# Where a weight matrix is split into two parts, and which engine takes the subtractions of the expert choice

## The diff under test

Relative attention splits only the first layer's projection weights (4 pieces instead of 24), and GpSimd waits for a group's adjusted queries before it does so. The other 20 pieces are split in local attention, for the next layer, in every fourth step of the first five layers: ScalarE copies the head as the last thing of its step, VectorE subtracts the tail as the last thing of its step, and SyncE's queue stores both two steps later, behind the transfers of that tile's values. ScalarE's fetch of the next layer's weights now waits for these stores. In the choice stage VectorE makes all tails, between a comparison and its count, straight from PSUM for the rows (the second copy of the rows is gone), and GpSimd has no work. In the gather the ring of 0/1 columns has eight places instead of four, the gather of the next pair of experts is cut after four tiles instead of five, and the first scatter columns of a pair are made ahead of the tail of the gathered rows.

```diff
--- before.py
+++ after.py
@@ -370,9 +370,12 @@
 PIECE = 768
 
 
-def projection_places():
-
-    return [(l, cols(c, PIECE)) for l in range(LAYERS) for c in range(3 * INNER // PIECE)]
+PIECES = 4
+
+
+def projection_places(l):
+
+    return [(l, cols(c, PIECE)) for c in range(PIECES)]
 
 
 def mlp(nc, K, name, src, stock, groups, func, nets, gates, fetch=()):
@@ -954,7 +957,6 @@
         shared = two_parts(M, "b1f_shared", [P, 2, per, P])
         scaled = M.sb("b1f_scaled", [P, 3, QW])
         out = two_parts(M, "b1f_out", [P, out_ring, QW])
-        raw_rows = M.sb("b1f_raw_rows", [P, 2, QW])
         count_ps = M.ps("b1f_count_ps", [P, WAYS, EXPERTS1])
         larger_ps = M.ps("b1f_larger_ps", [P, EXPERTS1])
         place_ps = M.ps("b1f_place_ps", [P, TILES, EXPERTS1])
@@ -971,29 +973,6 @@
                     sp.dma_start(to, array).then_inc(S.fetched, 16)
                 sp.wait_ge(S.fetched, 16 * len(fetch))
 
-            @block.gpsimd
-            def _(pool):
-                pool.wait_ge(S.w_headed, 1)
-                pool.tensor_tensor(shared.tail[:], u.raw[:], shared.head[:].bitcast(F32), ALU.subtract) \
-                    .then_inc(S.w_tailed, 1)
-                def tail_rows(n):
-                    pool.wait_ge(S.x_copied, 2 * (n + 1))
-                    pool.tensor_tensor(rows.tail[:, 4 * n:4 * n + 4].rearrange("p t d -> p (t d)"),
-                                       raw_rows[:, n % 2],
-                                       rows.head[:, 4 * n:4 * n + 4].rearrange("p t d -> p (t d)")
-                                       .bitcast(F32), ALU.subtract).then_inc(S.x_tailed, 1)
-                tail_rows(0)
-                for n in range(n_units):
-                    if n % 2 == 0 and n // 2 + 1 < QUARTERS:
-                        tail_rows(n // 2 + 1)
-                    pool.wait_ge(S.headed, n + 1)
-                    if n >= out_ring:
-                        pool.wait_ge(S.y_added, n - out_ring + 1)
-                    pool.tensor_tensor(out.tail[:, n % out_ring], scaled[:, n % 3],
-                                       out.head[:, n % out_ring].bitcast(F32), ALU.subtract) \
-                        .then_inc(S.tailed, 1)
-                pool.wait_ge(S.x_tailed, QUARTERS)
-
             @block.tensor
             def _(pe):
                 def count(r):
@@ -1006,7 +985,7 @@
 
                 def turn_rows(n):
                     if n:
-                        pe.wait_ge(S.x_copied, 2 * n)
+                        pe.wait_ge(S.x_tailed, n)
                     for j in range(4):
                         ins = pe.transpose(turned[:, cols(j, P)], xn[:, cols(4 * n + j, P)], K.ident[:])
                     ins.then_inc(S.x_turned, 1)
@@ -1081,11 +1060,8 @@
                 act.activation(shared.head[:], u.raw[:], ACT.Copy).then_inc(S.w_headed, 1)
                 def copy_rows(n):
                     act.wait_ge(S.x_turned, n + 1)
-                    if n >= 2:
-                        act.wait_ge(S.x_tailed, n - 1)
                     act.activation(rows.head[:, 4 * n:4 * n + 4].rearrange("p t d -> p (t d)"), turned[:],
                                    ACT.Copy).then_inc(S.x_copied, 1)
-                    act.activation(raw_rows[:, n % 2], turned[:], ACT.Copy).then_inc(S.x_copied, 1)
                 copy_rows(0)
                 for n in range(n_units):
                     if n % 2 == 0 and n // 2 + 1 < QUARTERS:
@@ -1109,6 +1085,20 @@
                     dve.scalar_tensor_tensor(out=x[:, cols(i, QW)], in0=y_ps[:, i % 2],
                                              scalar=u.b2[:, 0:1], in1=x[:, cols(i, QW)], op0=ALU.add,
                                              op1=ALU.add).then_inc(S.stored, 1)
+
+                def tail_rows(n):
+                    dve.wait_ge(S.x_copied, n + 1)
+                    dve.tensor_tensor(rows.tail[:, 4 * n:4 * n + 4].rearrange("p t d -> p (t d)"), turned[:],
+                                      rows.head[:, 4 * n:4 * n + 4].rearrange("p t d -> p (t d)")
+                                      .bitcast(F32), ALU.subtract).then_inc(S.x_tailed, 1)
+
+                def tail(n):
+                    dve.wait_ge(S.headed, n + 1)
+                    if n >= out_ring:
+                        dve.wait_ge(S.y_added, n - out_ring + 1)
+                    dve.tensor_tensor(out.tail[:, n % out_ring], scaled[:, n % 3],
+                                      out.head[:, n % out_ring].bitcast(F32), ALU.subtract) \
+                        .then_inc(S.tailed, 1)
 
                 chain(dve.memset(best[:], 2.0 ** -126))
                 for r in range(rounds):
@@ -1123,6 +1113,15 @@
                     dve.tensor_tensor(above[:], probs[:].unsqueeze(2).to_broadcast(
                         [P, TILES, WAYS, EXPERTS1]), tried[:].unsqueeze(1).to_broadcast(
                         [P, TILES, WAYS, EXPERTS1]), ALU.is_ge).then_inc(S.compared, 1)
+                    if r == 0:
+                        dve.wait_ge(S.w_headed, 1)
+                        dve.tensor_tensor(shared.tail[:], u.raw[:], shared.head[:].bitcast(F32),
+                                          ALU.subtract).then_inc(S.w_tailed, 1)
+                    elif r <= QUARTERS:
+                        tail_rows(r - 1)
+                    for n in (2 * (r - 2), 2 * (r - 2) + 1):
+                        if 0 <= n < n_units:
+                            tail(n)
                     if r in (6, 8, 10):
                         store((r - 6) // 2)
                     dve.wait_ge(S.counted, r + 1)
@@ -1151,6 +1150,7 @@
                 dve.tensor_tensor(ranks[:], place_ps[:], kept[:], ALU.add).then_inc(S.rank_ready, 1)
                 dve.wait_ge(S.rank_ready, 1)
                 dve.wait_ge(S.kept_done, 2)
+                dve.wait_ge(S.x_tailed, QUARTERS)
                 dve.wait_ge(S.stored, QUARTERS)
 
 
@@ -1174,8 +1174,8 @@
     per = HIDDEN1 // P
     duos = EXPERTS1 // 2
     chunks = SLOTS1 // P
-    s_ring, t_ring = 4, scatter.shape[1]
-    turned_at = 5
+    s_ring, t_ring = 8, scatter.shape[1]
+    turned_at = 4
     pass_tiles = 4 * 2 * chunks
     with ExitStack() as ctx:
         M = Memory(nc, ctx)
@@ -1475,13 +1475,13 @@
                 weight_tails(1)
                 selections(0, 12, TILES)
                 for p in range(duos):
+                    if p:
+                        spreads(p - 1, 0)
                     dve.wait_ge(S.gathered, TILES * (p + 1))
                     dve.wait_ge(S.got_headed, p + 1)
                     dve.tensor_tensor(got.tail[:].rearrange("p e s -> p (e s)"), got_ps[:],
                                       got.head[:].rearrange("p e s -> p (e s)").bitcast(F32),
                                       ALU.subtract).then_inc(S.got_tailed, 1)
-                    if p:
-                        spreads(p - 1, 0)
                     scores(p)
                     if p:
                         spreads(p - 1, 1)
@@ -1493,11 +1493,11 @@
                         spreads(p - 1, 3)
                     if p + 1 < duos:
                         weight_tails(2 * p + 2)
-                        selections(p + 1, 0, turned_at + 1)
+                        selections(p + 1, 0, s_ring)
                     make_rows(2 * p)
                     make_rows(2 * p + 1)
                     if p + 1 < duos:
-                        selections(p + 1, turned_at + 1, TILES)
+                        selections(p + 1, s_ring, TILES)
                         weight_tails(2 * p + 3)
                 for m in range(2 * chunks):
                     spreads(duos - 1, m)
@@ -1968,7 +1968,7 @@
     def nth(step):
         return 16 * (step // 2 + 1)
 
-    places = projection_places()
+    places = projection_places(0)
 
     def pieces_of(g):
         return [n for n in range(len(places)) if n * GROUPS // len(places) == g]
@@ -2085,6 +2085,8 @@
                             pool.tensor_scalar(k_op[:, g % K_RING, kind], k_op[:, g % K_RING, 0],
                                                extra[:, 1 + kind:2 + kind], None, ALU.add) \
                                 .then_inc(S.k_kinds, 1)
+                        if g:
+                            pool.wait_ge(S.less_ready, half * g)
                         for n in pieces_of(g):
                             split_piece(n)
                     pool.wait_ge(S.k_kinds, 2 * GROUPS)
@@ -2336,11 +2338,12 @@
                             skewed = bass.AP(place.tensor, place.offset + P - 1,
                                              [[QW - 1, P], [P * QW, 2], [1, BAND]])
                             sp.dma_start(band[:, r % BANDS], skewed).then_inc(band_loaded[r % 2], 16)
-                        if t < STEPS and t % QT in (4, 7):
-                            for n in pieces_of(t // QT)[t % QT // 5:t % QT // 5 + 1]:
-                                store_piece(n)
-                                if n + 2 < len(places):
-                                    load_piece(n + 2)
```

(45 more changed lines are left out.)

## The computation

```python
def _L1_attn_ref(x, Wqkv, bqkv, Wr, br):
    content = jnp.einsum('bhik,bhjk->bhij', q, k) / scale
    rp = jnp.einsum('bhik,rk->bhir', q, Wr) + br
    pos = jnp.take_along_axis(rp, offsets, axis=-1)
    attn = jax.nn.softmax(content + pos, axis=-1)
    ...
def _L1_ffn_ref(x, gate, W1, b1, W2, b2, Ws1, bs1, Ws2, bs2):
    probs = jax.nn.softmax(jnp.einsum('gsd,de->gse', x, gate), axis=-1)
    scores, token_idx = jax.lax.top_k(flat_probs, k=capacity)
    tok = flat_x[token_idx]
    h = jax.nn.gelu(jnp.einsum('ecd,edh->ech', tok, W1) + b1[:, None, :])
    out_tok = jnp.einsum('ech,ehd->ecd', h, W2) + b2[:, None, :]
    scaled = out_tok * scores[..., None]
    routed = jnp.zeros_like(flat_x).at[token_idx.reshape(-1)].add(scaled.reshape(E * capacity, D))
    shared = gelu(x @ Ws1 + bs1) @ Ws2 + bs2
    return routed + shared
...
for i in range(6):        # local attention: Wqkv[i] is 128 x 3072
    x = attn_layer(shift_tokens(x), Wqkv[i], q_scale[i], k_scale[i], Wo[i]) + x
    x = ffn_layer(shift_tokens(x), ln_g[i], ln_b[i], W1[i], b1[i], W2[i], b2[i]) + x
```

## The kernel as it stood

| | us |
|---|---|
| time before, median of 3 runs (3822.09 to 3833.31) | 3831.99 |
| the profiled execution | 3834.24, span 3832.5 |

### Its profile

The page is one execution under the profiler, slowest core; times in us unless marked ns, Lnnn a source line. Parts: engine busy times, 40 slices in busy tenths (PEclk is TensorE's granted clock), DMA queues, the critical chain, the costliest instruction groups (busy, mean ns, idle before and its releaser), DMA issues. The chain is left out here.

```text
span 3832.5 us, 104703 instructions
## 1 busy us (share of the span) xinstructions
PE 3282.9 (86%) x41905; PEld 2176.0 (57%) x41905; DVE 2912.3 (76%) x5708; ACT 2320.8 (61%) x4446; POOL 1538.5 (40%) x898
## 2 busy tenths in 40 slices
PE   6669668888886876999999999989999976999898
PEld 3347532333334645777777777777777753222785
DVE  6958747777765767888888888878888846886685
ACT  3437425777774225777777777777777742555572
POOL 3830013222213006777677676767777720000000
PEclk8879767999998988999999999999999986999899
DMA  1000038888850211332332332332332211100000
GB/s 40 0 6 6 9 122 280 266 267 269 264 168 21 92 44 47 93 98 64 87 97 62 92 96 64 89 94 60 90 92 67 64 28 65 38 22 13 15 16 12
DMA packets 188654, 327.70 MB, mean 86 GB/s; under 512 B 38652, under 2 KB 78589, under 8 KB 185477
## 3 DMA queue, kind: packets, MB, share of 16 engines
q1 hardware_dynamic: 184996, 304.93, 26.9%
q10 hardware_dynamic: 3168, 16.02, 1.4%
HBM read 126.93 MB, written 93.36 MB: 57 GB/s over the span
## 5 line engine op out<-in xcount | busy, mean ns | idle before, releaser
L2861 POOL TENSOR_TENSOR b2f_norm<-b2f_norm,b2f_minus_half 128x16 f32<-128x16 f32 x192 | 556.0, 2923 | 272.8 <-DVE b2f_norm L3244 272.8
L2919 PE MATMUL b2f_q_ps<-b2f_wqkv,b2f_x_parts 128*128 128x512 f32 x1152 | 326.7, 419 | 26.1 <-POOL b2f_x_parts L2893 8.6
L2256 ACT ACTIVATE b1a_weights<-b1a_b_ps 128x512 f32<-128x512 f32 x512 | 277.2, 596 | 38.9 <-PE b1a_b_ps L2181 36.9
L2851 POOL TENSOR_TENSOR b2f_q<-b2f_q,b2f_q_part 128x1024 f32<-128x1024 f32 x96 | 227.9, 2374 | 175.1 <-DVE b2f_q_part L3234 175.1
L2393 DVE TENSOR_REDUCE b1a_tops<-b1a_a_ps 128x1 f32<-128x512 f32 (+3 forms) x512 | 244.6, 502 | 24.6 <-PE b1a_a_ps L2137 23.0
L2919 PEld LDWEIGHTS b2f_q_ps<-b2f_wqkv,b2f_x_parts 128*128 128x128 f32 x1152 | 205.9, 192 | 84.8 <-issue 22.9
L2264 ACT ACTIVATE b1a_e_sb<-b1a_e_ps 128x512 f32<-128x512 f32 x256 | 153.0, 597 | 161.1 <-PE b1a_e_ps L2123 159.0
L2256 ACT ACTIVATE b3a_weights<-b3a_b_ps 128x512 f32<-128x512 f32 (+3 forms) x384 | 161.2, 502 | 136.0 <-PE b3a_b_ps L2191 134.8
L3243 DVE TENSOR_REDUCE b2f_norm<-xn 128x16 f32<-128x1024 f32 x192 | 234.2, 1220 | 11.9 <-ACT xn L3113 5.1
L3131 ACT ACTIVATE b2f_prob<-b2f_even_ps,b2f_bias,b2f_norm 128x64 f32<-128x64 f32 x768 | 232.6, 451 | 2.5 <-DVE b2f_bias L3260 2.4
L3131 ACT ACTIVATE b2f_prob<-b2f_odd_ps,b2f_bias,b2f_norm 128x64 f32<-128x64 f32 x768 | 232.7, 445 | 1.2 <-issue 0.6
(11 more groups left out here) (571 smaller groups left out, 9084.2 us busy)
## 6 DMA issues: line engine op xcount, KB each, us to landing
b2f_values<-b2f_v_rows SPq DMA_DIRECT2D x1534, 64.0 KB, 2.0
position_scratch<-b1a_e_sb SPq DMA_DIRECT2D x128, 512.0 KB, 4.4
b1a_band<-position_scratch SPq DMA_DIRECT2D x128, 384.0 KB
b2f_wqkv<-wqkv_parts ACTq DMA_DIRECT2D x10, 1024.0 KB, 9.5
b1a_piece<-in_b2f_wqkv SPq DMA_DIRECT2D x24, 384.0 KB, 5.9
wqkv_parts<-b1a_piece_head SPq DMA_DIRECT2D x24, 384.0 KB, 4.8
wqkv_parts<-b1a_piece_tail SPq DMA_DIRECT2D x24, 384.0 KB, 5.4
b2f_turn<-in_c_rotary SPq DMA_DIRECT2D x6, 1024.0 KB, 5.4
```

The lines of the kernel that those rows point to most:

```text
L2256: act.activation(weights[:, s % P_RING, c, lo:QW], b_room(s, c)[:, lo:QW], ACT.Exp).then_inc(S.exps_ready, 1)
L2851: pool.tensor_tensor(G.q[:, g % 2], G.q[:, g % 2], G.q_part[:], ALU.add) \
L2861: pool.tensor_tensor(part, part, G.minus_half[:, 0:HEADS], ALU.pow) \
L2919: ins = pe.matmul(ps, a, weights(b), start=(n == 0), stop=(n == 2))
```

## Measured

The kernel now needs 1.8% more time.

The kernel after takes 3892.31 us (median; 3890.64 to 3896.16), the kernel before, run beside it, 3827.45 us. The ratio is 1.0175, 95% interval 1.0163 to 1.0188 (the two medians alone give 1.0169): slower by about 1.7%.

A forecast was written before the change was run, and what follows sets the result against it. Local attention was taken to decide: 1720 of 3832.5 us, with TensorE, VectorE and ScalarE nearly full. Terms of +65 less 10 made +55 us, so 3885 us, range 3825 to 3930, with a 0.78 chance of slower.

The forecast's parts named there:

- The wait for the head copy: Local attention, every fourth step: VectorE's rotation about 3.0 us late, 2.4 passed on; twenty pieces make 48 us, 30 counted.
- The wait for the stores: Local attention, layer ends: weight fetch waits for stores, ScalarE stands up to 9 us, projection slips 6 to 8; 35 us.
- Relative attention: Relative attention stage: shorter queues and less DMA traffic give 0 to 10 us, since nobody waited long for GpSimd.
- The choice stage: Choice stage: VectorE takes about 15 us of new work but loses the slowing beside GpSimd and fills waits; counted 0.
- The deeper ring and the new order in the gather: Gathered experts: the deeper ring of 0/1 columns was forecast to give 5 us.

## Looking back

### Why the prediction came out right, and which of its terms were off

The change made the kernel slower by about 1.7% (3827.45 to 3892.31 us) because in local attention it put two new waits on the chain of work: VectorE waiting for ScalarE's head copy of each piece, and ScalarE waiting, at each layer's end, for the last piece's stores. Each was shown alone. The kernel after lay 64.9 us above the kernel before. With VectorE's subtraction one step later, and nothing else changed, the kernel took 3823.51 us beside 3822.59 us for the kernel before, 0.9 us above it; with only the stores one step earlier it took 3852.79 us, 30.2 us above it. The prediction of 3885 us had both waits, and its total was near. That the total was so near is luck: it had local attention 33 us too low and the gain of the stages ahead 30 us too low, and these two errors cancelled.

- **The wait for the head copy: mechanism right, term too small.** Forecast: VectorE 3.0 us late, 2.4 us passed on to ScalarE, and of the resulting 48 us only 30 counted, since other steps would have slack. Measured: VectorE waits 1.85 us and works 0.96, ScalarE stands 2.44 us, TensorE 2.79 us, and the step is 3.48 us longer on average, 69.6 us over 20 pieces. There was no slack to count on: 19 of the 20 steps are longer by 2.6 us or more. And one link was missing: behind 14 of the pieces the granted clock fell after TensorE's pause (0.51 in the step that was looked at, where 16 matmuls that took 2.05 us took 3.46), and these steps are 3.9 us longer; the five with such a pause and no fall are 2.8 us longer. The length of the copy itself was also forecast low (0.85 against 0.95 us).
- **The wait for the stores: mechanism right, term somewhat too large.** Forecast: ScalarE stands up to 9 us, 35 us over five layer ends. Measured: 8.68 us in the end that was looked at, steps 4.8 to 6.0 us longer, 27.6 us over the five ends. With the stores a step earlier these went to 0.2 us. Local attention became 41 us shorter in the profile; what made up the other 14 us was not shown, and some of it lies in steps that vary by as much between kernels with the same code there.
- **Relative attention: this step failed.** Forecast: 0 to 10 us, since nobody waited for long for GpSimd. Measured: 35.2 us less. The prediction looked at who waits for GpSimd's results. What cost was that VectorE's short operations stood still while GpSimd's ran. The prediction had read just this slowing in the choice stage (2.19 against 1.22 us for the same comparison), and did not look for it here. The timeline of the kernel before shows it at the end of a group:

```profile
729.79 2.85 POOL L2085 TENSOR_SCALAR b1a_k_op<-b1a_k_op,b1a_extra 128x1024 bf16<-128x1024 bf16 x1
...
731.74 0.93 DVE L2411 COPY b1a_shift<-b1a_band 128x16 f32<-128x16 f32 x1
...
733.50 1.80 POOL L2075 TENSOR_TENSOR b1a_piece_tail<-b1a_piece,b1a_piece_head 128x768 fp32r<-128x768 f32 x1
733.55 1.82 DVE L2419 TENSOR_TENSOR b1a_shift<-b1a_shift,b1a_shift_cols 128x48 f32<-128x48 f32 x1
...
737.03 0.61 PE L2137 MATMUL b1a_a_ps<-b1a_k_op,b1a_q_op 64*128 64x512 bf16 x1 [3.02 <-DVE b1a_tops L2393]
```

  and that of the kernel after the same operations without GpSimd beside them:

```profile
754.90 0.17 DVE L2414 COPY b1a_shift<-b1a_band 128x16 f32<-128x16 f32 x1
...
755.86 0.22 DVE L2422 TENSOR_TENSOR b1a_shift<-b1a_shift,b1a_shift_cols 128x48 f32<-128x48 f32 x1
```

  The subtraction on 128x48 numbers took 1.82 us, as long as the GpSimd subtraction of the piece beside it, and 0.22 us without. (The copy at 731.74, 0.93 against 0.17 us, met GpSimd's copy of the keys, which the kernel after makes too, at another time.) TensorE then stood 3.02 us and ran at half clock behind it. The stretches of the kernel before (us from the start, length, busy time of PE, PEld, DVE, ACT and POOL with counts, granted clock, DMA share, GB/s):

```profile
735.00:737.00 2.00, 0.00 (x0) 0.00 (x0) 1.86 (x8) 0.00 (x0) 0.30 (x1) 0.83 1.04 395
737.00:739.00 2.00, 1.97 (x7) 0.69 (x8) 2.00 (x6) 0.90 (x2) 0.00 (x0) 0.50 0.45 164
739.00:741.00 2.00, 2.00 (x11) 1.26 (x11) 1.19 (x6) 0.67 (x2) 0.00 (x0) 0.50 0.72 243
```

  Groups with two pieces took 36.4 to 37.7 us before; from the second group on, the kernel after took 33.5 to 34.1 us for each. The Trainium skill, "SBUF — State Buffer", section "SBUF: two separate sides", says that GpSimd shares a port pair with VectorE operations that have two SBUF inputs or run in a two-port mode, and that whoever comes first keeps it for the whole instruction. This trace agrees: 1.82 against 0.22 us for such an operation. It is mainly the place of the work that counts, not its amount: with all 24 pieces back on GpSimd, but each behind the group's adjusted queries, the kernel took 3792.15 us, and with that one wait removed 3817.13 us. So some 25 of the 35 us came from one line, and moving 20 pieces into local attention was not needed for it.
- **The choice stage: the term of zero was wrong.** Forecast: 15 us of new VectorE work, paid by waits filled and by the end of the slowing beside GpSimd. Measured: the stage grew from 55.0 to 65.8 us. The slowing did end; the comparison took 1.22 us in all 11 rounds, where it had taken up to 2.35. But a round went from 4.7 to 5.7 us. A tail stands ahead of the chain that every round ends with, and it waits for its head:

```profile
1153.71 0.68 DVE L1091 TENSOR_TENSOR b1f_rows_tail<-b1f_turned_ps,b1f_rows_head 128x512 fp32r<-128x512 f32 x1
1156.18 0.69 DVE L1099 TENSOR_TENSOR b1f_out_tail<-b1f_scaled,b1f_out_head 128x512 fp32r<-128x512 f32 x1 [1.79 <-ACT b1f_out_head L1058]
1157.77 0.69 DVE L1099 TENSOR_TENSOR b1f_out_tail<-b1f_scaled,b1f_out_head 128x512 fp32r<-128x512 f32 x1 [0.89 <-ACT b1f_out_head L1058]
1158.38 0.22 DVE L1128 SCALAR_TENSOR_TENSOR b1f_enough<-b1f_count_ps,b1f_tried 128x64 f32<-128x64 f32 x1
```

  The waits of that stage in the kernel after (engine, line, waited for: us in total, times, longest) hold 18.0 us of this kind, which the kernel before had on GpSimd (7.4 us), where they cost less:

```profile
DVE b1f_out_tail L1099 <- ACT b1f_out_head L1058: 18.0, 8, 3.4
```

  That this wait is the cause was read from the trace and not tried alone.
- **The deeper ring and the new order in the gather: right in sign, less than half of the size.** Forecast 5 us, measured 13.1 us less. For the 0/1 columns TensorE's matmuls stood 3.6 us instead of 9.0, and its weight loads 4.8 us instead of 10.2. Which of the three edits there brought how much was not tried.

In sum: forecast +65 in local attention and -10 ahead of it, measured +98.4 and -39.6.

One thing stays open. Local attention with the code of before took 1718.0, 1702.2 and 1702.0 us in three kernels (the kernel before, and the two with all pieces back in relative attention), so up to 16 us of such a stage vary without a change of its code; the time for which TensorE waited for freshly fetched weights varied with it (6.2, 0.9 and 3.1 us), but that is not all of it.

### What to carry to other kernels

Work added to a pipeline in which every engine is nearly full is cheap or dear by its place: the same 0.95 us subtraction cost 3.48 us a piece where the engine had to wait in order for another engine's last operation, and nothing measurable one step later. A VectorE operation with two inputs in SBUF stood still here beside one of GpSimd (1.82 against 0.22 us), so ask of GpSimd's work not only who waits for its result, but which short chain of VectorE it meets; a wait that keeps it off that chain gave 25 us here. Where a transfer has to have landed before a queue goes on, put its issue a whole step ahead of that, and not behind the step's other transfers.

### What the runs showed of the hardware that was not expected

- A pause of TensorE of less than 3 us can cost more than itself, but does not always. After 2.79 us (local attention) and 3.02 us (relative attention) the granted clock stood at 0.51 and 0.50 for about 3 and 7 us. Of the 19 pauses of 2.5 to 2.9 us behind a piece in local attention, 14 were followed by a lowered clock and five were not; nor was one of 3.12 us at 1485.78 in the kernel before. In relative attention after the change the stretches between 633 and 1033 us all had a clock of 1.00, before it 0.93 to 0.97.
- Not every VectorE operation stands still beside GpSimd. One that reads one operand from PSUM and one from SBUF keeps its length. In the kernel before, beside the same kind of GpSimd subtraction:

```profile
709.86 1.81 POOL L2075 TENSOR_TENSOR b1a_piece_tail<-b1a_piece,b1a_piece_head 128x768 fp32r<-128x768 f32 x1
710.72 0.43 DVE L2388 CUSTOM_DVE_ANT_0 b1a_summed<-b1a_a_ps,b1a_band 128x256 f32<-128x256 f32 x1
```

  It took 0.43 us there and 0.41 to 0.43 with GpSimd idle.
